# Attention block: ScalarE issues the transfers of the score maxima's rows, SP keeps the stacks

**Profile.** How to read it: one execution, slowest core, us unless ns; L and a number is a source line. 1 busy time by engine, 2 the same in 40 slices (tenths; PEclk the granted TensorE clock), 3 DMA queues, 4 the chain that set the end, 5 groups by cost and what they waited for, 6 DMA issues and landing times.

```text
span 611.4 us, 13733 instructions
## 1 busy us (share of the span) xinstructions
PE 525.0 (86%) x4259; PEld 400.8 (66%) x4259; DVE 444.4 (73%) x1211; ACT 310.0 (51%) x639; POOL 211.8 (35%) x332
## 2 busy tenths in 40 slices
PE   2678987888888888888897999999999999999994
PEld 1456754555555555555553668888888888888893
DVE  7575876777577776777787636797879796877765
ACT  1222564566466566566555454554545554546441
POOL 7730632233222333322312102343525161616131
PEclk9977998999799999999988789999999999999998
DMA  8522211222022221122300010010102010100000
GB/s 238 196 71 70 80 45 47 72 80 77 15 79 70 79 78 36 54 79 70 97 20 11 11 46 1 1 43 2 45 1 43 0 43 0 43 0 26 1 18 18
DMA packets 33654, 30.66 MB, mean 50 GB/s; under 512 B 3223, under 2 KB 32452, under 8 KB 33492
## 3 DMA queue, kind: packets, MB, share of 16 engines
q1 hardware_dynamic: 33620, 30.23, 17.4%
HBM read 10.78 MB, written 2.14 MB: 21 GB/s over the span
## 4 chain that ended last, share of the span: by engine, by line
PE 41%; DVE 27%; SPq 10%; issue 7%; POOL 5%; ACT 4%; DMA 4%; DVEq 0%; POOLq 0%; ACTq 0%
SPq L378 9%; PE smax L845 8%; PE pv L755 7%; PE st L1006 5%; DVE row_max L1271 5%; PE smax L1031 4%; DMA stacks<-max_rows 3%; PE mx L894 3%; DVE v_blocks L1346 3%; DVE gen_t L1368 2%; DVE st L1180 2%; DVE gen_abs L1368 2%; POOL qk_parts L346 2%; ACT v_blocks L689 2%; PE st L851 1%
## 5 line engine op out<-in xcount | busy, mean ns | idle before, releaser
L1271 DVE TENSOR_REDUCE row_max<-smax 128x2 f32<-128x512 f32 x256 | 168.5, 684 | 68.5 <-PE smax L845 66.4
L625 ACT ACTIVATE prob<-st 128x512 f32<-128x512 f32 x256 | 145.9, 594 | 130.9 <-PE st L851 130.5
L845 PE MATMUL smax<-stacks 60*128 60x256 f32 x512 | 111.5, 323 | 43.0 <-DVE row_max L1271 23.9
L698 ACT ACTIVATE prob<-smax,vec_cols 128x512 f32<-128x512 f32 x128 | 86.3, 684 | 101.3 <-PE smax L1031 101.3
L845 PEld LDWEIGHTS smax<-stacks 60*128 60x128 f32 x512 | 74.5, 194 | 87.8 <-DVE row_max L1271 38.7
L1031 PE MATMUL smax<-stacks 128*128 128x512 f32 x384 | 119.7, 420 | 0.0
L851 PE MATMUL st<-stacks 62*128 62x256 f32 x512 | 112.7, 325 | 0.7 <-ACT prob L625 0.7
L1006 PEld LDWEIGHTS st<-ew_rot,prob 128*128 128x128 f32 x768 | 99.3, 191 | 20.8 <-ACT prob L698 9.0
L1006 PE MATMUL st<-ew_rot,prob 128*128 128x128 f32 x768 | 102.4, 276 | 7.8 <-ACT prob L698 7.8
L851 PEld LDWEIGHTS st<-stacks 62*128 62x128 f32 x512 | 74.8, 194 | 2.7 <-ACT prob L625 1.2
L1346 DVE SCALAR_TENSOR_TENSOR v_blocks<-st,w_gate,v_blocks 128x128 f32<-128x128 f32 x192 | 53.9, 342 | 28.8 <-PE st L1006 28.5
(11 more groups left out here) (213 smaller groups left out, 794.3 us busy)
## 6 DMA issues: line engine op xcount, KB each, us to landing
stacks<-qk_parts SPq DMA_DIRECT2D x128, 128.0 KB, 2.4
w_ffn<-in_w_ffn SPq DMA_DIRECT2D x1, 2051.0 KB, 16.5
gate_b<-mod_dram SPq DMA_DIRECT2D x16, 128.0 KB, 2.9
mod_b<-mod_dram SPq DMA_DIRECT2D x16, 128.0 KB, 2.9
out<-prob SPq DMA_DIRECT2D x8, 256.0 KB, 2.3
stacks<-max_rows SPq DMA_DIRECT2D x64, 8.0 KB
mod_b<-mod_dram SPq DMA_DIRECT2D x16, 64.0 KB, 3.0
w_attn<-in_w_attn SPq DMA_DIRECT2D x1, 768.0 KB, 5.0
```

Source lines behind the costliest of these rows:

```text
L625: act.activation(prob[:, n % 8, :], st_bank[n % 2][:], ACT.Exp, scale=SCALE).then_inc(exp_done, 1)
L698: act.activation(hid[:, c % 4, :], smax_bank[c % 2][:], ACT.Gelu, bias=b1c[:, c:c + 1]).then_inc(gelu_ok, 1)
L845: return pe.matmul(smax_bank[n % 2][:, SEQ * t:SEQ * (t + 1)], q_stack[row:row + TERMS, un, m, P * t:P * (t + 1)], k_stack[row:row + TERMS ...
L1271: dve.tensor_reduce(row_max[:, (u + 1) % 2, place(n, u + 1)[2], :], smax_bank[n % 2][:].rearrange("p (t k) -> p t k", t=TPB), AX_X, ALU.ma ...
```

**Old kernel.**

| | us |
|---|---|
| median of 3 runs | 608.11 |
| lowest, highest | 602.33, 608.91 |
| profiled execution | 613.13 |
| its span in the profile | 611.4 |
| busy: PE, DVE, ACT, POOL | 525.0, 444.4, 310.0, 211.8 |
| chain that ended last, share of SPq L378 | 9% |

**Computes.**

```python
mod = (_silu(c) @ wmod).reshape(16, 6, 1, 128)       # shift, scale, gate for both halves
h = _layernorm(x) * (1 + ca) + sa
x = x + ga * attention(h)       # 16 batches, 256 tokens, 16 heads of 8: every token sees all 256
h = _layernorm(x) * (1 + cb) + sb
x = x + gb * ffn(h)             # dense MLP and 6 experts (top 2), rotated by expm(gens), gated mix

def attention(h):
    q, k, v = proj(h, wq, bq), proj(h, wk, bk), proj(h, wv, bv)
    p = softmax(q @ k.T / sqrt(8))
    return (p @ v) @ wo + bo
```

**Modification.** The function that issues the maxima's rows moves from SP's program to ScalarE's. There it stands right behind each of the two copies of a batch, waits for that copy, and issues the two transfers. SP keeps the stacks, the gates and the loads. The semaphores and their counts stay.

```diff
@@ sync
-            def max_dma(b, u, r):
-
-                need(sp, max_row_ok, 2 * b + r + 1)
-                for part in range(2):
-                    row = TERMS + part
-                    sp.dma_start(q_stack[row:row + HALF + 1:HALF, u, 4 * r:4 * r + 4, :].bitcast(F32).rearrange("a h (t q) -> a (h t) q", t=TPB),
-                                 max_rows[8 * TPB * part:8 * TPB * (part + 1), r, :]).then_inc(max_in[r], 16)
-
...
                 if 0 <= f < BATCH:
-                    max_dma(b, u, 1)
...
                     stack_dma((u + 3) % BUFS)
-                if 0 <= f + 1 < BATCH:
-                    max_dma(b + 1, (u + 1) % BUFS, 0)
@@ scalar
+            def max_dma(b, u, r):
+                act.wait_ge(max_row_ok, 2 * b + r + 1)
+                for part in range(2):
+                    row = TERMS + part
+                    act.dma_start(q_stack[row:row + HALF + 1:HALF, u, 4 * r:4 * r + 4, :].bitcast(F32).rearrange("a h (t q) -> a (h t) q", t=TPB),
+                                  max_rows[8 * TPB * part:8 * TPB * (part + 1), r, :]).then_inc(max_in[r], 16)
+
...
                     if n == SLOT["max_evac1"] and live:
                         max_evac(b, 1, my)
+                        max_dma(b, u, 1)
...
                     if n == SLOT["max_evac0"] and smax:
                         max_evac(b + 1, 0, my)
+                        max_dma(b + 1, (u + 1) % BUFS, 0)
```

**Outcome.** Run time went up by 2.0%.

| | before | after |
|---|---|---|
| median, us | 608.1 | 621.1 |
| lowest, highest | 602.3, 608.9 | 614.9, 625.0 |
| profiled execution, us | 613.1 | 623.6 |
| its span in the profile | 611.4 | 621.8 |
| mean granted clock of TensorE there | 0.96 | 0.941 |

The kernel became slower: the ratio is 1.0196, with a 95% interval of 1.0131 to 1.026. The ratio leaves out one of the four executions after, a slow one (625.0 us at a clock of 0.936), without which the median after is 618.65 us. A granted clock of 1 is 2.4 GHz, and 0.5 is 1.2 GHz. The profiled execution of before lies 5 us above its median, so the spans differ by 10.4 us and the medians by 13.

The account below looks back on a forecast made before the run. The prediction took TensorE's waits at attention's batch boundaries to set the pace. Minus 18 us of waits removed, plus 16 us for ScalarE's issuing, came near zero: 606 us, range 596 to 616.

Parts of the forecast that it names:

- The wait at the batch boundary sets the pace: Attention's batch boundary: TensorE, busy about 15.6 of each 18.3 us, waits there for the maxima's rows, 14.8 us in 11 places.
- issuing earlier takes some 18 us away: Batch boundary: rows issued by ScalarE at about 261.4 land before 265, so nearly all 18 us of waiting go.
- ScalarE loses 1.4 us at each of the two places: Behind both copies of a batch: ScalarE waits for its copy and issues two transfers, 1.4 us in which no activation starts.
- 1.0 us reaches TensorE behind the first half's copy: Behind the first-half copy: two exponentials and the turned output follow, so about 1.0 us of 1.4 delays TensorE.
- 0.2 us behind the second: Behind the second-half copy: ScalarE has an idle stretch soon after, so only 0.2 us is counted.
- The 0.4 us of slack: Behind the first-half copy: the turned output ended at 262.49 and TensorE took it at 262.90, leaving 0.4 us.
- Waits for DVE's row maxima absorb a few us, so the cost is 16: Over 16 batches: 1.2 us each is 19 us, minus a few where DVE's row maxima hold TensorE anyway, about 16 us.
- The cost is the waits alone: Whole kernel, unsaid: the sum counted only waits of TensorE, with no term for longer matmuls or a lower clock.
- The other side: Attention: ScalarE's full 2.8 us a batch reaches TensorE, 45 us against 18 saved; half absorbed, about 618 us; slower chance 0.27.

**Why the prediction was wrong.**

The main cause: ScalarE stands still for 1.27 us behind each of its two copies of a batch while it issues two transfers. With SP issuing all rows, the first half's ahead of the eight stacks (below: SP issuing early), the kernel took 584.8 us; against that the issuing on ScalarE costs 36 us (621.1). The wait that the change took away was worth 23 us (608.1 to 584.8). The difference is the 13 us by which the kernel became slower. With one idle transfer behind each copy on top of SP's early issue, ScalarE stood still for 0.71 us and the kernel took 602.5 us; so the loss goes by the standstill. Most of it, 29 us of the 36, comes from the first half's rows: with these alone issued by ScalarE the kernel took 614.0 us.

- **The wait at the batch boundary sets the pace, and issuing earlier takes some 18 us away.** It held. After the change no such wait is left, and with SP issuing early an undisturbed batch (one at full clock) fell from 18.39 to 17.21 us, 1.2 us in each of some 15 batches, which is 18 us. The whole time fell by 23 us. In the profile before, two of twelve batches ran at a mean granted clock of 0.92 and 0.85 (1 is 2.4 GHz, 0.5 is 1.2 GHz) and took 21.1 and 22.2 us, and in the other kernel none did; that this is the rest is argued, not shown.
- **ScalarE loses 1.4 us at each of the two places.** It held: 1.27 us, of which two issues of 0.53 us each. The Trainium skill, "Perfetto Trace Analysis", section "DMA Instruction — HWDGE (DVE, Sync)", says that a sequencer is free for its next instruction only once the descriptors are made. The trace agrees: in the changed kernel two issues began at 220.46 us and took 1.07 us, and the next exponential started at 221.70, after both.
- **Of this 1.0 us reaches TensorE behind the first half's copy, by way of the turned output, and 0.2 us behind the second.** The sizes were near, the way was not. TensorE waits two slots on for the exponential of slot 11, 0.83 to 1.00 us in the full batches; no wait of the changed kernel names the turned output. The 0.4 us of slack also rested on a misread row: the matmul at 262.90 us before does not take the turned output, it overwrites the tile from which that had been copied (the product with the turned output begins at 263.17). With the first half alone on ScalarE an undisturbed batch took 18.45 us, 1.2 us above the 17.21, and with both halves 18.57.
- **Waits for DVE's row maxima absorb a few us, so the cost is 16.** The absorption is there: these waits are 15.1 us after the change, and 22.8 us with SP issuing early. TensorE's idle time is 12.7 us longer in the changed kernel than in that one (80.6 against 67.9 us), not far from 16.
- **The cost is the waits alone.** This step, unsaid in the sum, failed, and with it the 16 us: the same 4259 matmuls were busy for 541.2 us, and with SP issuing early for 514.6, which is 26.6 us that the sum put at nothing. By place, between these two profiles lie 39.3 us. Twelve full batches hold 24 of them: some 16 as 1.3 us in each batch at full clock (18.5 against 17.2 us), half of that idle time and half longer matmuls, for which no cause was found; and 8 in the four batches that ran at a mean clock of 0.84 to 0.91 and took 20.0 to 21.4 us. Attention's last three steps hold 6 more, and 9.5 lie behind the last rows' copy (260.7 to 270.2). There the issue stands in front of the last turn of the rotations; TensorE waited 1.39 us for it and then ran 20 us at 1.2 GHz. With that one issue back on SP the stage took 262.2 us, though the whole kernel still 616.6. That the waits for exponentials make the clock fall in the four batches is argued, not shown; a fall begins at the end of such a wait or soon behind it in each, as with those that ended at 107.11 us (1.00 us) and 240.91 us (0.83 us).
- **The other side: ScalarE's full 2.8 us a batch reaches TensorE, or half of it, for about 618 us.** The time came near 618, but by luck. By the prediction's own numbers half of the stalls gives 608 - 18 + 22, 612 us, and all of them 635; and a full-clock batch lost 1.3 us, the half, while the rest came with the clock and with the end of attention, of which that side says nothing.

The Trainium skill, "TensorE: Matmul & The Clock Gate", section "A second HAM failure mode: psum-queue depth-cycling", tells of a kernel whose short idle times between groups of matmuls made the clock go back and forth between its two levels. The trace agrees so far as the falls named here came with or just behind pauses of 1.00, 0.83 and 1.39 us; most pauses of that length had none.

**What to carry to other kernels.**

To move a transfer to another engine's queue moves its issue time into that engine's program: look at what stands behind the new place and who waits for it, not at how busy the engine is (ScalarE was busy half of the span). The same two issues cost 1.2 us a batch where exponentials that TensorE needs soon stand behind them, and next to nothing at the other copy, except in the last batch. When a transfer is late because others stand before it in one queue, first try another order in that queue; here SP issuing the first half's rows ahead of the eight stacks gave 3.5%, and the second queue lost 2%. And count a pause of TensorE not by its length alone, but look at the granted clock behind it.

**What the runs showed of the hardware.**

- A pause of TensorE of some 1 us can be followed by a stretch at 1.2 GHz, and most such pauses are not: in the changed kernel, between 60 and 360 us, there are 17 pauses of 0.83 to 1.44 us, and the clock fell at the end of seven of them or less than 2 us behind. The view by stretches of the changed kernel around a pause that ended at 240.91 us:

```profile
240.10:240.90 0.80, 0.00 (x0) 0.00 (x0) 0.00 (x0) 0.64 (x2) 0.00 (x0) 1.00 0.77 207
...
241.20:247.50 6.30, 6.30 (x40) 4.23 (x39) 3.04 (x8) 2.59 (x6) 1.56 (x4) 0.50 0.37 106
```

  Here the clock fell as TensorE took up work, and it stayed at 0.50 for 6.3 us in which TensorE was busy throughout. A pause of 0.97 us one batch earlier, at 222.44 us, left the clock at 1.00. What tells the two apart stays open.
- The stretch at 1.2 GHz behind the last copy lasted 20 us although TensorE was busy for 19.84 of 20.10 us.
- Two transfers of 16 rows of 512 bytes took ScalarE 1.43 us together where they went from one tile to another, row for row, and 1.07 us where they went into the query stack; one alone took 0.51 us. The reason was not looked for.
